# Self-attention stage of a decoder layer: the diagonal's transpose moved behind the scores, values and expansion one step later

## The chip, the cores and the metric

The program runs on one core of one Trainium2 chip. The metric is device time in microseconds (us) from the start to the end of one execution. The median of three timed runs is compared. A profile of one further execution shows every instruction of the engines: TensorE (PE, with its weight loads as PEld), VectorE (DVE), ScalarE (ACT), GpSimd (POOL), and the DMA queue that SyncE (SP) issues.

## What is computed

A decoder layer in float32 on x of 32 batches x 100 tokens x 256: self-attention, cross-attention with a context of 361 tokens, and an expert layer, each followed by a residual sum and a layer norm. The change touches self-attention alone, the first of three stages that run one after another. Cut to what matters:

```
scores = einsum('nbsd,nbSd->nbsS', K, Q) / sqrt(64)      # 16 heads of 64
scores = triu(scores); scores = where(scores == 0, -inf, scores)
attn   = softmax(scores, axis=-1)
v_down = einsum('nbss,nbsd->nbsd', attn, x @ WV_down)    # only attn's diagonal is used
delta  = mean(einsum('nbsd,nde->nbse', v_down, WV_up), axis=0)
x1     = layernorm(x + (x + delta))
```

Only the diagonal of the softmax is used: each token's value vector is scaled by the weight of the token for itself, its "share".

## The kernel before

**Tiling.** The 32 batches are taken in 8 groups (g) of 4, that is 400 tokens. In a group the 16 heads are taken as 8 chunks (c) of 2, that is 128 rows of Q, K or V. One step n = 8g + c is one chunk of one group; there are 64. A float32 product of Q, K, V or of the expansion is made of three passes with the operands split into a high and a low part.

**Order of the work.** Nothing is planned at run time. Each engine runs the same loop over positions, and `run(engine, [(lag, part), ...])` writes out, for each position p, the parts in the order of the list, each for step p - lag. So an engine's order is fixed, and an instruction that waits holds all behind it on its engine. Engines meet through semaphores only.

**Parts of a step**, with the lag that each has before the change:

- PE, in this order: `turn_shares` (4, L241: transposes the 100 x 8 shares to 8 x 100), `project_qk` (0, L214: 12 matmuls), `score` (1, L233: 8 matmuls in two halves), `values` (4, L214: 6 matmuls into the only bank `v_ps`), `expand` (7, L259: 12 matmuls into the group's sum).
- ACT: `share_copy` (4, L294: the transposed shares out of PSUM), `evacuate` (0, L274 and L278: q and k out of PSUM), `exps` (2, L286: 8 exponentials with row sums), `values_hi` (5, L317: high part of the scaled values), and once per group `next_tokens_hi` (L299, at chunk 4).
- POOL: `pick` (2, L331: multiplies the exponentials by the identity), `values_lo` (6, L337: low part of the scaled values), and once per group `inverse_root` (8, L342).
- DVE: once per group `add_up` (8, L393), then `scale_values` (5, L384: values times shares), `mask` (1, L357, L363, L367: mask and row maximum), `shares` (3, L373, L374, L378: diagonal over sum), once per group `statistics` (8, L402 to L408), `normalize` (9, L415) and `next_tokens_lo` (L422, at chunk 5).
- SP: `spread` (4): writes the 8 x 100 shares to DRAM (L185), waits, and reads them back spread over 2 x 64 partitions (L188, two DMAs) into `shareT`. Once per group a load of x (L176), a load of turned x (L162) and a store of the result (L180).

**Waits around the change.** `turn_shares` waits for `share_ready` of its step. `values` waits until `v_ps` is scaled for the step before (`v_scaled`). `scale_values` waits for the spread shares, for its values, and, since `vT` has two buffers, for `values_lo` of two steps before (`vT_split`). `values_hi` and `values_lo` wait for `expand` of two steps before. `score` waits until `mask` has read the score banks of the step before. `shareT`, `share_rows` and the DRAM strip `shares` have two buffers each.

Of the kernel before, what the change touches and what calls it, by code (L numbers as in the profile page):

```python
# [13 lines left out]
F32 = mybir.dt.float32  # L14
# [4 lines left out]
ALU = mybir.AluOpType  # L19
# [3 lines left out]
B, S, E = 32, 100, 256  # L23
# [4 lines left out]
N1, D1 = 16, 64  # L28
C1 = N1 * D1 // 128
GB = 4  # L30
G1 = B // GB
GS = GB * S
# [33 lines left out]
def self_attention(nc, io):  # L66
# [11 lines left out]
    with ExitStack() as ctx:  # L78
# [5 lines left out]
        share_ps, v_ps = bank[4], bank[5]  # L84
# [19 lines left out]
        inv = sb("a_inv", [S, 2, GB])  # L104
        share = sb("a_share", [S, 2, 2 * GB])
        share_rows = sb("a_share_rows", [2 * GB, 2, S])
        shareT = sb("a_shareT", [128, 2, GS])
        vT = sb("a_vT", [128, 2, GS])
        vT_hi, vT_lo = (sb(f"a_vT_{half}", [128, 2, GS], F32R) for half in ("hi", "lo"))
        x_nat = sb("a_x_nat", [S, GB, E])  # L110
# [15 lines left out]
        exp_done, diag_ready, sums_ready, share_ready = (sem(n) for n in ("a_exp_done", "a_diag_ready", "a_sums_ready", "a_share_ready"))  # L126
        rows_ready, rows_evac, rows_out, v_ready, v_scaled = (sem(n) for n in (
            "a_rows_ready", "a_rows_evac", "a_rows_out", "a_v_ready", "a_v_scaled"))
        shareT_in = [sem(f"a_shareT_in{p}") for p in range(2)]
        vT_hi_made, vT_split = sem("a_vT_hi_made"), sem("a_vT_split")  # L130
        delta_steps, added, stats_done, var_ready, rstd_ready, x1_ready = (
            sem(n) for n in ("a_delta_steps", "a_added", "a_stats_done", "a_var_ready", "a_rstd_ready", "a_x1_ready"))
# [12 lines left out]
        def run(eng, stages):  # L145
            positions = schedule(stages)
            positions(0, 0)
            positions(1, 1)
            with eng.Fori(1, G1 // 2) as pair:
                for u in range(2):  # L150
                    positions(2 * pair + u, u)
            positions(G1, 0)
            positions(G1 + 1, 1)
# [3 lines left out]
        @block.sync  # L157
        def _(sp):
            def load_turned(g):

                wait(sp, x_split, g)
                sp.dma_start(x_raw[:, :, :], io["xT"][:, :, bass.ds(g * GS, GS)]).then_inc(xT_in, 16)  # L162

            load_turned(0)
            sp.dma_start(w[0][:, :, :], io["wq"]).then_inc(w_in[0], 16)
            sp.dma_start(w[1][:, :, :], io["wk"]).then_inc(w_in[1], 16)
            sp.dma_start(below[:, :], io["below"]).then_inc(consts_in, 16)
            sp.dma_start(ident[:, :], io["ident"]).then_inc(consts_in, 16)
            sp.dma_start(w[2][:, :, :], io["wv"]).then_inc(w_in[2], 16)
            sp.dma_start(wu[:, :, :], io["wu"]).then_inc(w_in[3], 16)  # L170
            x_of = io["x"].rearrange("(g b) s e -> g s b e", b=GB)
            x1_of = io["x1"].rearrange("(g b s) e -> g s b e", b=GB, s=S)

            def load(g):
                wait(sp, added, GB * g)
                sp.dma_start(x_nat[:, :, :], x_of[g]).then_inc(x_in, 16)  # L176

            def store(g):
                sp.wait_ge(x1_ready, g + 1)
                sp.dma_start(x1_of[g], y[:, :, :]).then_inc(x1_out, 16)  # L180

            def spread(g, c, n, u):

                sp.wait_ge(rows_evac, n + 1)
                sp.dma_start(io["shares"][c % 2], share_rows[:, c % 2, :]).then_inc(rows_out, 16)  # L185
                sp.wait_ge(rows_out, 16 * n + 16)
                for h in range(2):
                    sp.dma_start(shareT[64 * h:64 * h + 64, c % 2, :].rearrange("p (b s) -> p b s", b=GB),  # L188
                                 io["shares"][c % 2].rearrange("(b h) s -> h b s", h=2)[h].partition_broadcast(D1)).then_inc(shareT_in[c % 2], 16)

            def later_load_turned(g, c, n, u):
                if c == 0:
                    load_turned(g + 1)

            def later_load(g, c, n, u):
                if c == 7 and not (isinstance(g, int) and g == 0):
                    load(g)

            def earlier_store(g, c, n, u):
                if c == C1 - 1:  # L200
                    store(g)

            load(0)
            run(sp, [(4, spread), (0, later_load_turned), (0, later_load), (9, earlier_store)])
            sp.wait_ge(x1_out, 16 * G1)

        @block.tensor
        def _(pe):
            def project(i, ps, c, u):

                cols = slice(128 * c, 128 * c + 128)
                for j, (half, x) in enumerate(((w_hi[i], x_hi), (w_lo[i], x_hi), (w_hi[i], x_lo))):
                    for k in range(KE):
                        last = pe.matmul(ps[:, 0:GS], half[:, k, cols], x[:, u, k, :],  # L214
                                         start=(j == k == 0), stop=(j == 2 and k == KE - 1))
                return last

            def project_qk(g, c, n, u):
                if c == 0:
                    pe.wait_ge(x_split, g + 1)  # L220
                for i, ps, ready, evac in ((0, q_ps, q_ready, q_evac), (1, k_ps, k_ready, k_evac)):
                    if isinstance(n, int) and n == 0:
                        pe.wait_ge(w_split, i + 1)
                    wait(pe, evac, n)
                    project(i, ps, c, u).then_inc(ready, 1)

            def score(g, c, n, u):
                pe.wait_ge(q_evac, n + 1)
                pe.wait_ge(k_evac, n + 1)
                for i in range(2):  # L230
                    wait(pe, masked, 2 * n - 1 + i)
                    for b in (2 * i, 2 * i + 1):
                        last = pe.matmul(score_ps[i][0:S, 2 * S * (b % 2):2 * S * (b % 2) + 2 * S],  # L233
                                         kT[:, c % 2, S * b:S * b + S], q_blk[:, c % 2, b].rearrange("p h s -> p (h s)"),
                                         start=True, stop=True)
                    last.then_inc(scores_ready, 1)

            def turn_shares(g, c, n, u):
                pe.wait_ge(share_ready, n + 1)
                wait(pe, rows_evac, n)  # L240
                pe.transpose(share_ps[0:2 * GB, 0:S], share[:, c % 2, :], ident[0:S, 0:S]).then_inc(rows_ready, 1)  # L241

            def values(g, c, n, u):
                if isinstance(n, int) and n == 0:
                    pe.wait_ge(w_split, 3)
                wait(pe, v_scaled, n)
                project(2, v_ps, c, u).then_inc(v_ready, 1)

            def expand(g, c, n, u):
                pe.wait_ge(vT_split, n + 1)  # L250
                if isinstance(n, int) and n == 0:
                    pe.wait_ge(w_split, 4)
                if c == 0:
                    wait(pe, added, GB * g)
                for b in range(GB):

                    cols = slice(S * b, S * b + S)
                    for j, (v, half) in enumerate(((vT_hi, wu_hi), (vT_lo, wu_hi), (vT_hi, wu_lo))):
                        last = pe.matmul(delta_ps[b // 2][0:S, E * (b % 2):E * (b % 2) + E], v[:, c % 2, cols],  # L259
                                         half[:, c, :], start=(c == j == 0 and b % 2 == 0), stop=(c == C1 - 1 and j == 2),  # L260
                                         skip_group_check=True)
                last.then_inc(delta_steps, 1)

            pe.wait_ge(consts_in, 32)
            run(pe, [(4, turn_shares), (0, project_qk), (1, score), (4, values), (7, expand)])

        @block.scalar
        def _(act):
# [30 lines left out]
                act.activation(x_hi[:, u], x_raw[:, :, :], ACT.Copy).then_inc(x_hi_made, 1)  # L299

            def next_tokens_hi(g, c, n, u):
                if c == 4:
                    tokens_hi(g + 1, 1 - u)

            def weights_hi(i):
# [14 lines left out]
            weights_hi(0)  # L320
            weights_hi(1)
            act.wait_ge(half_set, 2)
            run(act, [(4, share_copy), (0, evacuate), (2, exps), (5, values_hi), (0, next_tokens_hi), (0, later_weights_hi)])

        @block.gpsimd
        def _(pool):
# [18 lines left out]
            pool.wait_ge(half_set, 1)  # L345
            pool.memset(q_blk[:, :, :, :, :], 0.0).then_inc(half_set, 1)
            pool.wait_ge(consts_in, 32)
            run(pool, [(2, pick), (6, values_lo), (8, inverse_root)])

        @block.vector  # L350
        def _(dve):
# [26 lines left out]
                dve.tensor_tensor(share[:, c % 2, :], flat(top), flat(inv), ALU.mult).then_inc(share_ready, 1)  # L378

            def scale_values(g, c, n, u):  # L380
                dve.wait_ge(shareT_in[c % 2], 16 * (n - c % 2) + 32)
                dve.wait_ge(v_ready, n + 1)
                wait(dve, vT_split, n - 1)
                dve.tensor_tensor(vT[:, c % 2, :], v_ps[:, 0:GS], shareT[:, c % 2, :], ALU.mult).then_inc(v_scaled, 1)  # L384

            def add_up(g, c, n, u):
                if c < C1 - 1:
# [34 lines left out]
                dve.tensor_tensor(x_lo[:, u], x_raw[:, :, :], raw(x_hi[:, u]), ALU.subtract).then_inc(x_split, 1)  # L422

            def next_tokens_lo(g, c, n, u):
                if c == 5:
                    tokens_lo(g + 1, 1 - u)

            def weights_lo(i):
# [4 lines left out]
            def later_weights_lo(g, c, n, u):  # L433
                if isinstance(n, int) and n in (2, 4):
# [3 lines left out]
            weights_lo(0)  # L438
            weights_lo(1)
            dve.wait_ge(consts_in, 32)  # L440
            run(dve, [(8, add_up), (5, scale_values), (1, mask), (3, shares), (8, statistics), (9, normalize), (0, next_tokens_lo),
                      (0, later_weights_lo)])


# [905 lines left out]
def decoder_layer(nc, io, phases="abc"):  # L1350


    with ExitStack() as ctx:
# [3 lines left out]
                io[name] = nc.dram_tensor(name, (rows, cols), F32).ap()  # L1357

        if "shares" not in io:
            io["shares"] = nc.dram_tensor("shares", (2, 2 * GB, S), F32).ap()  # L1360

        if "a" in phases:
            self_attention(nc, io)
# [106 lines left out]
```

## Time and profile before

| | us |
|---|---|
| median of three runs | 1638.54 (1637.36 to 1639.28) |
| the profiled execution's own time | 1640.57 |
| its span, first to last instruction | 1638.7 |
| PE busy in it | 1421.5 (87%) |
| DVE busy | 1052.1 (64%) |
| ACT busy | 719.5 (44%) |
| POOL busy | 541.0 (33%) |

The three stages follow one another. Self-attention takes the time to about 559 us, cross-attention and the experts the rest. The shares of the whole span therefore say little about the first stage; its own windows, waits and timeline have to be read. All times of rows are us from the start of the span unless marked ns.

### The profile page before, as it was taken

What the parts mean: (1) busy time and instruction counts of PE and PEld (TensorE: products, weight loads), DVE (VectorE), ACT (ScalarE), POOL (GpSimd) and SP (SyncE); (2) the same over time, 40 slices, a digit from 0 to 9 for tenths busy, and PEclk for the clock granted to TensorE, in tenths of its full rate; (3) what the DMA queues carried; (4) which work ended last, traced back from release to release, by engine and by line L of the source; (5) the groups of instructions that cost most, each with busy time, mean ns of one, the idle gap of its engine ahead of it and who ended that gap; (6) DMA issues with size and microseconds to landing.
All of it is one profiled execution on the core that took longest, in us unless ns stands there. A gap on an engine that the chain in (4) does not pass through costs nothing. (4 is left out here: it accounts for less than half of the span.)

```text
span 1638.7 us, 33838 instructions
## 1 busy us (share of the span) xinstructions
PE 1421.5 (87%) x10594; PEld 1209.5 (74%) x10595; DVE 1052.1 (64%) x2485; ACT 719.5 (44%) x2193; POOL 541.0 (33%) x483
## 2 busy tenths in 40 slices
PE   5787778777877489999999999999999827999997
PEld 5677777777777478888888888888888615777775
DVE  5667767677677267777777777777777532444443
ACT  6566666666666134444444444444444301222221
POOL 2233433334334433432344323443233220222222
PEclk9999999999999789999999999999999958999999
DMA  3112112112121311211111110111111033100100
GB/s 141 35 27 57 47 36 56 36 46 55 26 56 39 92 42 60 67 49 47 42 51 51 49 46 26 51 51 49 47 42 35 12 96 133 31 29 29 32 29 13
DMA packets 74859, 80.13 MB, mean 49 GB/s; under 512 B 43625, under 2 KB 64585, under 8 KB 74282
## 3 DMA queue, kind: packets, MB, share of 16 engines
q1 hardware_dynamic: 69530, 64.71, 14.3%
q0 software_dynamic: 3968, 7.63, 1.5%
q10 hardware_dynamic: 1296, 7.01, 1.3%
q8 instruction: 29, 0.48, 0.1%
q14 instruction: 36, 0.29, 0.1%
HBM read 66.84 MB, written 12.99 MB: 49 GB/s over the span
## 5 line engine op out<-in xcount | busy, mean ns | idle before, releaser
L829 ACT ACTIVATE down<-b_bank 120x300 f32<-120x300 f32 (+3 forms) x384 | 194.1, 506 | 274.1 <-PE b_bank L726 270.1
L970 DVE TENSOR_REDUCE b_neg_max<-b_bank 125x1 f32<-125x361 f32 (+1 forms) x416 | 213.2, 529 | 103.7 <-PE b_bank L708 103.4
L644 POOL TENSOR_TENSOR b_q_hi<-b_qT_hi,b_block_of 96x500 fp32r<-96x500 f32 (+1 forms) x96 | 109.1, 1161 | 444.7 <-DVE b_qT_hi L912 444.7
L331 POOL TENSOR_TENSOR a_diag<-a_probs,a_ident 100x800 f32<-100x800 f32 x64 | 122.6, 1915 | 330.9 <-ACT a_probs L286 330.9
L286 ACT ACTIVATE a_probs<-a_scores,a_neg_max 100x100 f32<-100x100 f32 x512 | 185.6, 366 | 0.0
L1186 PE MATMUL c_bank<-gate_up,c_x_T 128*128 x512 | 160.0, 466 | 0.6 <-ACT c_x_T L1236 0.6
L708 PE MATMUL b_bank<-b_k_hi,b_q_hi 97*125 97x362 f32 (+1 forms) x416 | 143.0, 347 | 2.7 <-DVE b_neg_max L970 1.6
L726 PE MATMUL b_bank<-b_q_hi,b_k_hi 98*120 98x300 f32 (+3 forms) x384 | 143.2, 373 | 0.2
L357 DVE SCALAR_TENSOR_TENSOR a_dead<-a_bank,a_below 100x400 f32<-100x400 f32 x128 | 73.4, 574 | 96.9 <-PE a_bank L233 90.7
L1186 PEld LDWEIGHTS c_bank<-gate_up,c_x_T 128*128 128x128 f32 x512 | 96.3, 193 | 50.1 <-issue 3.7
L726 PE MATMUL b_bank<-b_q_hi,b_k_lo 98*120 98x300 f32 (+3 forms) x384 | 132.5, 345 | 0.0
L726 PE MATMUL b_bank<-b_q_lo,b_k_hi 98*120 98x300 f32 (+3 forms) x384 | 132.3, 345 | 0.0
L241 PE MATMUL a_bank<-a_ident,a_share 100*8 100x100 f32 x64 | 16.0, 251 | 109.5 <-DVE a_share L378 109.5
L644 POOL TENSOR_TENSOR b_q_lo<-b_qT_lo,b_block_of 96x500 fp32r<-96x500 f32 (+1 forms) x96 | 103.6, 1102 | 0.0
L233 PE MATMUL a_bank<-a_q_blk,a_kT 128*100 128x200 f32 x512 | 98.1, 335 | 0.0
L1342 DVE TENSOR_TENSOR c_hidden<-c_gate,c_bank 128x352 f32<-128x352 f32 x64 | 33.4, 521 | 99.8 <-PE c_bank L1186 99.8
L286 ACT ACTIVATION_READ_ACCUMULATOR a_probs<-a_scores,a_neg_max 100x1 f32 x512 | 97.0, 190 | 0.0
L241 PEld LDWEIGHTS a_bank<-a_ident,a_share 100*8 100x8 f32 x64 | 5.3, 83 | 124.1 <-DVE a_share L378 112.6
L738 PE MATMUL b_bank<-down 120*32 120x100 f32 (+1 forms) x3072 | 92.7, 253 | 0.0
L1154 POOL TENSOR_TENSOR c_rstd<-c_veps,c_half 128x1 f32<-128x1 f32 x32 | 18.1, 567 | 225.4 <-DVE c_veps L1322 225.4
L274 ACT ACTIVATE a_q_blk<-a_bank 64x400 f32<-64x400 f32 x128 | 63.9, 499 | 62.0 <-PE a_bank L214 61.1
L1209 PE MATMUL c_bank<-down,c_h_T 128*128 x384 | 88.3, 379 | 1.5 <-DVE c_h_T L1334 1.5
(185 smaller groups left out, 3573.6 us busy)
## 6 DMA issues: line engine op xcount, KB each, us to landing
a_shareT<-shares SPq DMA_DIRECT2D x128, 100.0 KB, 2.9
down<-in_ctxT SPq DMA_DIRECT2D x32, 362.0 KB, 3.0
gate_up<-in_gate_up SPq DMA_DIRECT2D x15, 704.0 KB, 5.6
gate_up<-x SPq DMA_DIRECT2D x64, 100.0 KB
down<-in_down ACTq DMA_DIRECT2D x8, 768.0 KB, 9.5
c_x_tile<-sorted SPq DMA_DIRECT2D x32, 128.5 KB, 2.1
a_x_raw<-in_xT SPq DMA_DIRECT2D x9, 400.0 KB, 3.8
a_x_nat<-in_x SPq DMA_DIRECT2D x8, 400.0 KB
```

The lines of the kernel that those rows point to most:

```text
L233: last = pe.matmul(score_ps[i][0:S, 2 * S * (b % 2):2 * S * (b % 2) + 2 * S], kT[:, c % 2, S * b:S * b + S], q_blk[:, c % 2, b].rearrange( ...
L286: last = act.activation(probs[:, c % 2, i, b, :], scores[:, c % 2, i, b, :], ACT.Exp, bias=neg_max[:, c % 2, i, b:b + 1], accum_out=total[ ...
L331: pool.tensor_tensor(diag[:, c % 2].rearrange("s i b t -> s (i b) t"), probs[:, c % 2].rearrange("s i b t -> s (i b) t"), eye, ALU.mult).t ...
L357: dve.scalar_tensor_tensor(out=dead[:, i], in0=sc, scalar=0.0, in1=low, op0=ALU.is_equal, op1=ALU.max).then_inc(dead_found, 1)
L644: pool.tensor_tensor(cols, raw(q[:, part, :]).unsqueeze(1).to_broadcast([PR, n, S]), block_of[:, h0:h0 + n].unsqueeze(2).to_broadcast([PR, ...
L708: pe.matmul(stream_ps[t % 3][0:w, 0:SC], q_hi[0:MASK_ROW + 1, p, col:col + w], k_hi[0:MASK_ROW + 1, p, part, :], start=True, stop=True).th ...
L726: last = pe.matmul(exp_ps[e % 2][0:n, 0:w], k[0:MAX_ROW + 1, p, part, c0:c0 + n], q[0:MAX_ROW + 1, p, col:col + w], start=(i == 0), stop=( ...
L738: last = pe.matmul(o_ps[32 * q:32 * q + 32, S * quad:S * quad + S], v[0:n, p, j, h, :], probs[0:n, j, S * h:S * h + S], start=(j == 0), st ...
L829: act.activation(probs[0:n, j, col:col + w], exp_ps[e % 2][0:n, 0:w], ACT.Exp).then_inc(exp_done, 1)
L970: dve.tensor_reduce(neg_max[0:w, t:t + 1], stream_ps[t % 3][0:w, 0:S2], AX_X, ALU.max, negate=True).then_inc(max_done, 1)
L1186: last = pe.matmul(ps[h][:, 0:QF], x_T[:, p, k, :], gu[:, bass.ds(x, 1), k, cols].rearrange("p a f -> p (a f)"), start=(k == 0), stop=(k = ...
L1209: last = pe.matmul(y_ps[:, 0:E], h_T[:, c, :], dn[:, bass.ds(x, 1), c, :].rearrange("p a e -> p (a e)"), start=(c == 0), stop=(c == FC - 1))
```

## The change

The transpose of the shares moves on PE from the head of a position to the place behind the scores, with its lag of 4 kept. `values` goes from lag 4 to 5 and `expand` from 7 to 8; all that follows them goes one position later too: `scale_values` 5 to 6, `values_hi` 5 to 6, `values_lo` 6 to 7, `add_up` and `statistics` 8 to 9, `normalize` 9 to 10, `inverse_root` 8 to 9, the store 9 to 10, the load of x from lag 0 to 1. ACT copies the transposed shares behind the exponentials instead of at the head. The high and low parts of the next group's tokens are made one position later (at chunks 5 and 6). As the spread shares now live one position longer, `shareT` and the DRAM strip have four buffers instead of two, with a semaphore each. The number and the shapes of the instructions stay as they were.

```diff
-        shareT = sb("a_shareT", [128, 2, GS])
+        shareT = sb("a_shareT", [128, 4, GS])
-        shareT_in = [sem(f"a_shareT_in{p}") for p in range(2)]
+        shareT_in = [sem(f"a_shareT_in{p}") for p in range(4)]
...
-                sp.dma_start(io["shares"][c % 2], share_rows[:, c % 2, :]).then_inc(rows_out, 16)
+                sp.dma_start(io["shares"][c % 4], share_rows[:, c % 2, :]).then_inc(rows_out, 16)
...
-            run(sp, [(4, spread), (0, later_load_turned), (0, later_load), (9, earlier_store)])
+            run(sp, [(4, spread), (0, later_load_turned), (1, later_load), (10, earlier_store)])
...
-            run(pe, [(4, turn_shares), (0, project_qk), (1, score), (4, values), (7, expand)])
+            run(pe, [(0, project_qk), (1, score), (4, turn_shares), (5, values), (8, expand)])
...
-                if c == 4:
+                if c == 5:
                     tokens_hi(g + 1, 1 - u)
...
-            run(act, [(4, share_copy), (0, evacuate), (2, exps), (5, values_hi), (0, next_tokens_hi), (0, later_weights_hi)])
+            run(act, [(0, evacuate), (2, exps), (4, share_copy), (6, values_hi), (0, next_tokens_hi), (0, later_weights_hi)])
...
-            run(pool, [(2, pick), (6, values_lo), (8, inverse_root)])
+            run(pool, [(2, pick), (7, values_lo), (9, inverse_root)])
...
-                dve.wait_ge(shareT_in[c % 2], 16 * (n - c % 2) + 32)
+                dve.wait_ge(shareT_in[c % 4], 8 * (n - c % 4) + 32)
...
-                if c == 5:
+                if c == 6:
                     tokens_lo(g + 1, 1 - u)
...
-            run(dve, [(8, add_up), (5, scale_values), (1, mask), (3, shares), (8, statistics), (9, normalize), (0, next_tokens_lo),
+            run(dve, [(9, add_up), (6, scale_values), (1, mask), (3, shares), (9, statistics), (10, normalize), (0, next_tokens_lo),
                       (0, later_weights_lo)])
```

## Rows read from the trace of the kernel before

**Rows 1.** Windows view, steady part of stage one: busy us (xinstructions), clock, DMA.
```profile
76.00:520.00 444.00, 353.60 (x2136) 337.71 (x2137) 318.10 (x667) 288.93 (x1158) 169.80 (x116) 0.99 0.18 43
```
**Rows 2.** Waits view, 60 to 530 us: waiter, releaser, total us, times, longest.
```profile
PE a_bank L241 <- DVE a_share L378: 95.4, 58, 1.9
...
DVE a_vT L384 <- POOL a_vT_lo L337: 34.0, 31, 1.1
```
**Rows 3.** Timeline, weight loads of one position: start, us, engine, line, operation, [idle before].
```profile
303.89 0.08 PEld L241 LDWEIGHTS a_bank<-a_ident,a_share 100*8 100x8 f32 x1 [1.85 <-DVE a_share L378]
...
306.08 1.36 PEld L233 LDWEIGHTS a_bank<-a_q_blk,a_kT 128*100 128x100 f32 x8
307.44 0.36 PEld L214 LDWEIGHTS a_bank<-a_x_hi,a_wv_hi 128*128 128x128 f32 x2
...
309.89 0.17 PEld L259 LDWEIGHTS a_bank<-a_wu_lo,a_vT_hi 128*100 128x100 f32 x1
...
311.91 0.08 PEld L241 LDWEIGHTS a_bank<-a_ident,a_share 100*8 100x8 f32 x1 [1.85 <-DVE a_share L378]
```
**Rows 4.** Timeline, DVE in the same position.
```profile
304.94 0.57 DVE L384 TENSOR_TENSOR a_vT<-a_bank,a_shareT 128x400 f32<-128x400 f32 x1 [1.11 <-POOL a_vT_lo L337]
307.13 1.25 DVE L357 SCALAR_TENSOR_TENSOR a_dead<-a_bank,a_below 100x400 f32<-100x400 f32 x2 [1.62 <-PE a_bank L233]
...
311.40 0.45 DVE L378 TENSOR_TENSOR a_share<-a_top,a_inv 100x8 f32<-100x8 f32 x1
```
**Rows 5.** Timeline, ACT and POOL around the same position.
```profile
303.77 1.04 POOL L337 TENSOR_TENSOR a_vT_lo<-a_vT,a_vT_hi 128x400 fp32r<-128x400 f32 x1
...
304.26 0.24 ACT L294 ACTIVATE a_share_rows<-a_bank 8x100 f32<-8x100 f32 x1 [0.59 <-PE a_bank L241]
...
305.45 1.01 ACT L274 ACTIVATE a_q_blk<-a_bank 64x400 f32<-64x400 f32 x2 [0.95 <-PE a_bank L214]
...
309.95 1.88 POOL L331 TENSOR_TENSOR a_diag<-a_probs,a_ident 100x800 f32<-100x800 f32 x1 [5.14 <-ACT a_probs L286]
```
**Rows 6.** Timeline, DVE and POOL: operations beside each other, and a share alone.
```profile
311.78 0.98 DVE L422 TENSOR_TENSOR a_x_lo<-a_x_raw,a_x_hi 128x800 fp32r<-128x800 f32 x1
311.79 1.88 POOL L337 TENSOR_TENSOR a_vT_lo<-a_vT,a_vT_hi 128x400 fp32r<-128x400 f32 x1
...
313.80 0.57 DVE L384 TENSOR_TENSOR a_vT<-a_bank,a_shareT 128x400 f32<-128x400 f32 x1 [1.05 <-POOL a_vT_lo L337]
...
529.44 0.17 DVE L378 TENSOR_TENSOR a_share<-a_top,a_inv 100x8 f32<-100x8 f32 x1
```
**Rows 7.** Timeline, DVE at a group's end: sum, statistics, next operation, normalize alone.
```profile
319.79 1.40 DVE L393 SCALAR_TENSOR_TENSOR a_y<-a_x_nat,a_bank 100x256 f32<-100x256 f32 x4
...
327.81 1.39 DVE L402 BATCH_NORM_STATS2 a_stats<-a_y 100x6 f32<-100x256 f32 x4
...
329.97 0.57 DVE L384 TENSOR_TENSOR a_vT<-a_bank,a_shareT 128x400 f32<-128x400 f32 x1
...
529.53 1.38 DVE L415 TENSOR_SCALAR a_y<-a_y,a_mv,a_rstd 100x256 f32<-100x256 f32 x4
```
**Rows 8.** Timeline, transposes at the heads of positions 9, 32, 33 and 64.
```profile
77.47 0.08 PEld L241 LDWEIGHTS a_bank<-a_ident,a_share 100*8 100x8 f32 x1 [1.83 <-DVE a_share L378]
...
261.98 0.08 PEld L241 LDWEIGHTS a_bank<-a_ident,a_share 100*8 100x8 f32 x1 [1.92 <-issue]
...
271.71 0.08 PEld L241 LDWEIGHTS a_bank<-a_ident,a_share 100*8 100x8 f32 x1 [1.90 <-DVE a_share L378]
...
522.89 0.08 PEld L241 LDWEIGHTS a_bank<-a_ident,a_share 100*8 100x8 f32 x1 [1.85 <-DVE a_share L378]
```
**Rows 9.** Timeline, first transpose (position 4) and the last large weight split.
```profile
32.52 0.33 PE L241 MATMUL a_bank<-a_ident,a_share 100*8 100x100 f32 x1 [5.33 <-DVE a_share L378]
...
42.22 2.28 DVE L431 TENSOR_TENSOR a_wu_lo<-a_wu,a_wu_hi 128x2048 fp32r<-128x2048 f32 x1
```
**Rows 10.** Timeline, DVE: the last scaling of values in the stage.
```profile
548.82 0.57 DVE L384 TENSOR_TENSOR a_vT<-a_bank,a_shareT 128x400 f32<-128x400 f32 x1 [6.04 <-DMA a_shareT<-shares]
```

More of the change, by code:

```diff
@@ L184, in spread @@
                 sp.wait_ge(rows_evac, n + 1)
-                sp.dma_start(io["shares"][c % 2], share_rows[:, c % 2, :]).then_inc(rows_out, 16)
+                sp.dma_start(io["shares"][c % 4], share_rows[:, c % 2, :]).then_inc(rows_out, 16)
                 sp.wait_ge(rows_out, 16 * n + 16)
                 for h in range(2):
-                    sp.dma_start(shareT[64 * h:64 * h + 64, c % 2, :].rearrange("p (b s) -> p b s", b=GB),
-                                 io["shares"][c % 2].rearrange("(b h) s -> h b s", h=2)[h].partition_broadcast(D1)).then_inc(shareT_in[c % 2], 16)
+                    sp.dma_start(shareT[64 * h:64 * h + 64, c % 4, :].rearrange("p (b s) -> p b s", b=GB),
+                                 io["shares"][c % 4].rearrange("(b h) s -> h b s", h=2)[h].partition_broadcast(D1)).then_inc(shareT_in[c % 4], 16)
             def later_load_turned(g, c, n, u):
@@ L380, in scale_values @@
             def scale_values(g, c, n, u):
-                dve.wait_ge(shareT_in[c % 2], 16 * (n - c % 2) + 32)
+                dve.wait_ge(shareT_in[c % 4], 8 * (n - c % 4) + 32)
                 dve.wait_ge(v_ready, n + 1)
                 wait(dve, vT_split, n - 1)
-                dve.tensor_tensor(vT[:, c % 2, :], v_ps[:, 0:GS], shareT[:, c % 2, :], ALU.mult).then_inc(v_scaled, 1)
+                dve.tensor_tensor(vT[:, c % 2, :], v_ps[:, 0:GS], shareT[:, c % 4, :], ALU.mult).then_inc(v_scaled, 1)
             def add_up(g, c, n, u):
@@ L1359, in decoder_layer @@
         if "shares" not in io:
-            io["shares"] = nc.dram_tensor("shares", (2, 2 * GB, S), F32).ap()
+            io["shares"] = nc.dram_tensor("shares", (4, 2 * GB, S), F32).ap()
         if "a" in phases:
```

## The prediction

> **What bounds the kernel now.** The page's shares cover three stages, so I read the first stage alone. The windows view of its steady part [rows 1] shows five engines and none full: over 444 us, or 54.8 positions of 8.1 us, PE is busy 353.6, DVE 318.1 (5.8 per position), ACT 288.9 (5.3), POOL 169.8 (3.1). No engine bounds it, so a chain must. The waits view names it [rows 2]: PE waits 58 times, 95.4 us in all, for DVE's share before the transpose. The timeline of one position (37) closes the loop. Call t the moment when PE can begin q and k, 303.97, right behind the transpose at 303.89. The weight loads [rows 3] show PE at work from 303.89 to 310.06 (309.89 and 0.17), then idle 1.85 us until the next transpose at 311.91: a period of 8.02 us, of which 6.17 are work. The transpose stands at the head, so q, k and the scores behind it start late, and the next shares need those scores: the scores reach DVE at t + 3.16 [rows 4], the mask, the maxima and the share take until 311.85 (4.72 us), PE goes on at 311.91. So one position of DVE and half a position of PE stand in one ring.
>
> A second ring has the same length. ACT begins q at t + 1.48; its evacuations and exponentials end when POOL picks at 309.95, t + 5.98; the pick ends at t + 7.86 [rows 5]. DVE's share ends 0.02 us after it. The share took 0.45 us there [rows 4], and 0.17 where POOL was idle [rows 6], so it is held by POOL's pick though it reads nothing of it. That is worth some 0.3 us of the ring.
>
> On this hold the Trainium skill, SBUF — State Buffer, section "SBUF: two separate sides", says that VectorE and GpSimd share a pair of ports under an exclusive lock, taken by whichever starts first and held for the whole instruction, for VectorE operations with two SBUF inputs or in a 2-port mode. By that rule, the trace agrees: 0.45 against 0.17 us.
>
> **The change, part by part. Steady positions.** PE's transpose (lag 4) and the share that it needs (made by DVE at lag 3) keep their distance, but PE now does q, k and the scores of the position first. The share is ready at t + 1.7 of the new frame (7.88 less a period of 6.2), and PE comes to the transpose at t + 3.5 (2.11 for q and k, 1.36 for the scores [rows 3]). Slack 1.8, so the wait of 1.85 goes. The moved transpose still costs its 0.08. No instruction is added. What is late next, one by one:
> - PE itself: the sum of its loads, 6.17; by the starts of its matmuls a few hundredths more. I take 6.20.
> - DVE: scale, mask, maxima, share need about 5.2 (4.65 by starts, 0.5 for scale), plus group work; it fits.
> - ACT: 5.3 per position. The copy of the shares (0.24 [rows 5]) now stands behind the exponentials, in a gap where ACT waits for the end of the expansion anyway: nothing. The next q is due 0.6 after ACT is free.
> - The spread starts some 5.7 us later in its position, but is read one position later, and the exponentials no longer stand behind it. In frames of 6.2 the copy is at t + 6, the spread shares are there some 5.5 us on (the tail row's way from transpose to scale is 543.1 to 548.82 [rows 10], 5.7 with the copy), about t + 11.7; they are needed at t + 15.2. With four buffers nothing is overwritten. Slack 3.5, less 2 where a store lies ahead.
> - POOL's chain into `values`: pick ends t + 7.86, `values_lo` (1.04) ends t + 8.86, scale runs to t + 9.56 (304.94 and 0.57 stand at that distance from the frame before), PE can start `values` at t + 9.62. PE wants it at 6.20 + 3.55 = t + 9.75. Slack only 0.13; it would bound a period of 6.07. This cover is the thinnest: each 0.1 us by which the chain is longer than I read it beyond that costs 0.1 per position.
>
> **Group work on DVE** uses up this slack, so PE stalls at `values`:
> - `next_tokens_lo`: it runs right when `values_lo` wants to start; `values_lo` then takes 1.88 instead of 1.04 and scale ends 0.84 later (313.80 against t + 8.97) [rows 6]. Stall 0.84 - 0.13 = 0.71.
> - `add_up` (1.33 by starts [rows 7]) ahead of scale, on a DVE already 0.8 late: scale ends at t + 3.84, stall 0.35.
> - `statistics` (327.81 to 329.97, 2.16 [rows 7]) behind the shares: in that position share ends at t + 8.89 (held by `values_lo`), statistics end near 11.0, scale 11.5. PE wants it at 6.55 + 3.55 = 10.1: stall 1.5.
> - `normalize`, 1.3 without POOL beside it [rows 7], ends at t + 10.65 and scale at 11.2, PE (late itself) wants it at 7.7 + 3.55 = 11.25: nothing.
>
> From position 9 (77.47) to 64 (522.89) there are 55 positions in 445.4 us [rows 8]. New: 55 x 6.20 = 341.0; 7 token splits x 0.71 = 5.0; 6 group ends x 1.85 = 11.1; together 357.1. **Saved 88.3 us.** A half-clock stretch (1.2 GHz granted) in one position made it 9.73 instead of 8.02 (261.98 to 271.71 [rows 8]); PE was idle 1.92 before it. Two such lie in these 55 positions; I leave 0 to 3 to either kernel, so ±4 us.
>
> **Head.** The first transpose, position 4, stays at 32.52, where it waits 5.33 us for the first share [rows 9]. But q, k and scores (3.5 us) now run inside this wait. From there DVE is the bound: mask to share 4.65 and the split of the last weights 2.2 (42.22, 2.28 [rows 9]) to 39.4; 4.65 to 44.0; scale, mask to share and token split, 0.5 + 4.65 + 0.9, to 50.1; 5.15 to 55.2; scale 0.5, then PE's values and expansion 2.6, so position 9 starts near 58.3. It was 77.47. **Saved 19.2**; part is PE at half clock in that stretch before, so 12 to 21.
>
> **Tail.** The last scaling at 548.82 waits 6.04 us for its spread shares [rows 10]. Spreads of the last steps can overlap more, but the extra position, the last group's sum ahead of the last mask and the store in SP's queue take most of it back: I count 24.7 us from position 64 to it, against 25.9. **Saved 1.5**, between -3 and 8. The end behind it is the same work.
>
> Sum: 88.3 + 19.2 + 1.5 = 109.0. The profiled execution took 1640.6, its span 1638.7 and 1.9 around it; 1640.6 - 109.0 = 1531.6. It is 2.0 above the median, so **1529.5 us**, a ratio of 1.071. Stages two and three are untouched.
>
> **Rivals.**
> - *A handoff binds each position* (`values` behind POOL's chain, a hop of 0.1 that I read too short, or ACT): period 6.5 to 6.9 instead of 6.2, which swallows part of the group stalls: 55 x 0.3 to 0.7 = +16 to +38, so 1546 to 1568. For it: slack 0.13 only, and DVE waits 34 us for `values_lo` already [rows 2]. Against: every hop is read from one ring that runs at these distances.
> - *Stalls are absorbed* (PE floor all through): 16 less and up to 4 from head or clock: 1510 to 1514. Against: DVE's group work, 6.5 us, comes in three lumps and only one step is buffered.
> - *Slower: POOL loses the ports.* With DVE denser, pick and `values_lo` could both be held. The row has 0.84 for one held `values_lo` [rows 6]; were the pick stretched alike (by 1.88) too, the chain into `values` grows from 9.62 to 12.34 and the period is 12.34 - 3.55 = 8.8: 55 x (8.8 - 8.1) = +38, head gain gone: about 1677. It decides for slower from a growth of 2.0 us (8.1 + 3.55 - 9.62). Against: of DVE's steady operations only the tiny share shows a hold; the masks and maxima ran beside the pick at its usual 1.88. The page named above gives the same bound for operations with two SBUF inputs, and by its rule masks that read PSUM and one SBUF tensor do not take part.
> - *The change doesn't free the ring:* were the share needed in the same position, the period would stay near 8.1, or be above it: 1638. Lags 3 and 4 speak against it.
>
> **Numbers.** Forecast 0.66 (1514 to 1545), handoff 0.18, absorbed 0.08, slower 0.04, no change 0.02, and 0.02 for a gain under 70 us by something unnamed. The range takes in the handoff and the absorbed case: 1511 to 1566. What a measurement can tell from no change is about 0.2%. Faster 0.94, same 0.02, slower 0.04.
>
> **What would show it.** Right: PE's wait for L378 gone from the steady part; starts of successive transposes 6.2 apart, with one of 6.9 and two or three longer at a group's end; PE's remaining waits before L214 `values`, released by DVE's L384; position 9 near 58 and the stage ending near 450. The position period beyond 6.3 in plain positions would show the handoff; `values_lo` or pick above their 1.04 and 1.88 the ports; waits of L384 for the spread DMA an error in the spread's slack. Wrong altogether: a wait before L241 that stays.

## The result, and the profile after

The changed kernel takes 1530.46 us (median of four, 1529.56 to 1530.82) against 1638.14 (four runs): ratio 0.934, 95% interval 0.9325 to 0.9358. The forecast was 1529.5 us in a range of 1511 to 1566. The profiled execution took 1530.35 us and its span is 1528.5, which is 110.2 us less than the span before.

The windows view of the changed kernel, steady part; columns as in [rows 1]:

```profile
58.00:409.00 351.00, 341.77 (x2137) 329.18 (x2137) 308.03 (x662) 281.17 (x1155) 172.32 (x116) 1.00 0.23 55
```

Nearly the same instructions as in [rows 1] (2137 matmuls against 2136) now pass in 351 us instead of 444. PE is busy 341.8 of them (97%): it has become the bound.

The waits view, 60 to 450 us, with part of the tail; the last line answers to the first of [rows 2]:

```profile
DVE a_vT L384 <- POOL a_vT_lo L337: 36.1, 33, 1.1
...
PE a_bank L214 <- DVE a_vT L384: 17.4, 23, 2.9
...
PE a_bank L241 <- DVE a_share L378: 0.4, 1, 0.4
```

The wait for the share before the transpose was 95.4 us in 58 waits and is gone but for one of 0.4 us. In its place stands the wait of `values` for the scale of the step before, in 23 positions only.

Weight loads of a plain position (transposes of positions 44 and 45), answering to [rows 3]:

```profile
286.98 0.09 PEld L241 LDWEIGHTS a_bank<-a_ident,a_share 100*8 100x8 f32 x1
287.14 0.30 PEld L214 LDWEIGHTS a_bank<-a_x_hi,a_wv_hi 128*128 128x128 f32 x2
...
289.64 0.31 PEld L214 LDWEIGHTS a_bank<-a_x_hi,a_wq_hi 128*128 128x128 f32 x2
...
291.75 1.36 PEld L233 LDWEIGHTS a_bank<-a_q_blk,a_kT 128*100 128x100 f32 x8
293.11 0.09 PEld L241 LDWEIGHTS a_bank<-a_ident,a_share 100*8 100x8 f32 x1
```

No line has an idle time in brackets. From transpose to transpose it is 6.13 us, and 6.13 to 6.17 in all plain positions. At a group's end the transposes of positions 39 to 43 stand 6.90, 6.39, 6.69 and 6.64 apart, 2.0 us over four plain ones. In each, `values` waits for the scale; the same view:

```profile
255.17 0.30 PEld L214 LDWEIGHTS a_bank<-a_x_hi,a_wv_hi 128*128 128x128 f32 x2 [0.86 <-DVE a_vT L384]
...
261.55 0.30 PEld L214 LDWEIGHTS a_bank<-a_x_hi,a_wv_hi 128*128 128x128 f32 x2 [0.34 <-DVE a_vT L384]
...
268.22 0.30 PEld L214 LDWEIGHTS a_bank<-a_x_hi,a_wv_hi 128*128 128x128 f32 x2 [0.62 <-DVE a_vT L384]
...
274.88 0.30 PEld L214 LDWEIGHTS a_bank<-a_x_hi,a_wv_hi 128*128 128x128 f32 x2 [0.59 <-DVE a_vT L384]
```

The marks of the stage: position 9 begins with q and k, position 64 with the scores, and the last scale is the one to set beside [rows 10].

```profile
59.12 0.31 PEld L214 LDWEIGHTS a_bank<-a_x_hi,a_wq_hi 128*128 128x128 f32 x2
...
412.46 1.30 PEld L233 LDWEIGHTS a_bank<-a_q_blk,a_kT 128*100 128x100 f32 x8
```

```profile
439.95 0.57 DVE L384 TENSOR_TENSOR a_vT<-a_bank,a_shareT 128x400 f32<-128x400 f32 x1 [3.21 <-DMA a_shareT<-shares]
```

| part | before | after | saved | forecast |
|---|---|---|---|---|
| head, to position 9 | 77.5 | 59.1 | 18.4 | 19.2 |
| positions 9 to 64 | 445.4 | 353.3 | 92.1 | 88.3 |
| tail, position 64 to the last scale | 25.9 | 27.5 | -1.6 | 1.5 |
| to the last scale | 548.8 | 440.0 | 108.9 | 109.0 |

Of the 110.2 us of span, 108.9 are saved before the last scale.

### The profile page after: what moved, and what is told of

Read it like the earlier page. It is cut to its first block and busy times, and to the rows that moved or that the text cites. A ratio compares the mean times of both kernels' runs of the same rounds, so it can differ in the third digit from the quotient of the medians.

```text
span 1528.5 us, 33838 instructions
## 1 busy us (share of the span) xinstructions
PE 1405.4 (92%) x10594; PEld 1198.0 (78%) x10595; DVE 1047.0 (68%) x2485; ACT 710.9 (47%) x2193; POOL 543.2 (36%) x483
## 5 line engine op out<-in xcount | busy, mean ns | idle before, releaser
L708 PEld LDWEIGHTS b_bank<-b_k_hi,b_q_hi 97*125 97x125 f32 (+1 forms) x416 | 77.0, 186 | 17.1 <-issue 8.7
L1209 PE MATMUL c_bank<-down,c_h_T 128*128 x384 | 88.3, 380 | 1.5 <-DVE c_h_T L1334 1.5
L233 PEld LDWEIGHTS a_bank<-a_q_blk,a_kT 128*100 128x100 f32 x512 | 85.0, 166 | 3.3 <-issue 1.4
L738 PEld LDWEIGHTS b_bank<-down 120*32 120x32 f32 (+1 forms) x3072 | 64.4, 109 | 27.9 <-ACT down L829 14.5
L976 DVE RECIPROCAL down<-b_bank 128x400 f32<-128x400 f32 x32 | 84.8, 2651 | 1.6 <-PE b_bank L749 1.6
```

The lines of the kernel that those rows point to most:

```text
L708: pe.matmul(stream_ps[t % 3][0:w, 0:SC], q_hi[0:MASK_ROW + 1, p, col:col + w], k_hi[0:MASK_ROW + 1, p, part, :], start=True, stop=True).th ...
L738: last = pe.matmul(o_ps[32 * q:32 * q + 32, S * quad:S * quad + S], v[0:n, p, j, h, :], probs[0:n, j, S * h:S * h + S], start=(j == 0), st ...
L976: dve.reciprocal(inv, misc_ps[:, 0:4 * S]).then_inc(inv_ready, 1)
L1209: last = pe.matmul(y_ps[:, 0:E], h_T[:, c, :], dn[:, bass.ds(x, 1), c, :].rearrange("p a e -> p (a e)"), start=(c == 0), stop=(c == FC - 1))
```

## The experiments

All ratios are to the kernel before, timed beside each run (medians of 1635.5 to 1639.9 us). The theory is that of the prediction: a ring through the share is opened, PE becomes the bound, and a chain from the exponentials to `values` lies just beneath it.

**Order alone.** The transpose goes behind the scores and ACT's copy behind the exponentials; lags and buffers stay those of before.

```diff
-            run(pe, [(4, turn_shares), (0, project_qk), (1, score), (4, values), (7, expand)])
+            run(pe, [(0, project_qk), (1, score), (4, turn_shares), (4, values), (7, expand)])
...
-            run(act, [(4, share_copy), (0, evacuate), (2, exps), (5, values_hi), (0, next_tokens_hi), (0, later_weights_hi)])
+            run(act, [(0, evacuate), (2, exps), (4, share_copy), (5, values_hi), (0, next_tokens_hi), (0, later_weights_hi)])
```

> The kernel before with the transpose behind the scores and ACT's copy behind the exponentials, but values, expansion and all behind them at their old lags (4, 7) and with two share buffers. My theory: the wait before the transpose goes, but the spread shares now come too late. The copy starts at t + 6.0, from copy to scale the tail showed 4.9 us, so scale starts at t + 10.9, ends at t + 11.5, and values can start at t + 11.55, which is 3.55 behind the next frame: period 8.0, so 1625 to 1645 us, with VectorE's L384 waiting for the DMA of the shares in nearly every position. Rival, the order alone brings the gain and the later lag is only room: 1530 to 1540 us.

Measured: 1579.56 us, ratio 0.964 (0.961 to 0.968). Both ranges, mine and the rival's, were missed. Waits view, 60 to 420 us:

```profile
DVE a_vT L384 <- DMA a_shareT<-shares: 77.5, 44, 3.1
...
PEld a_bank L214 <- DVE a_vT L384: 51.8, 41, 2.5
```

The mechanism is as expected: the scale waits for the spread shares in 44 positions, and `values` behind it. Its price is not: the transposes of positions 9 and 64 are 393.5 us apart, 7.15 per position and not 8.0. About half of the positions come in pairs of a long one (7.6 to 8.1) and a short one (6.1 to 6.3); most others lie between. I come back to this below. The order alone brings 58 of the 108 us; the later lag, with the two more buffers, takes the wait for the spread shares out of the way and brings the rest.

**Lag alone.** Values, expansion and the four buffers as in the changed kernel, transpose and copy at the head.

```diff
-            run(pe, [(0, project_qk), (1, score), (4, turn_shares), (5, values), (8, expand)])
+            run(pe, [(4, turn_shares), (0, project_qk), (1, score), (5, values), (8, expand)])
...
-            run(act, [(0, evacuate), (2, exps), (4, share_copy), (6, values_hi), (0, next_tokens_hi), (0, later_weights_hi)])
+            run(act, [(4, share_copy), (0, evacuate), (2, exps), (6, values_hi), (0, next_tokens_hi), (0, later_weights_hi)])
```

> The changed kernel with the transpose back at the head of a position on TensorE and the copy back at the head on ScalarE; values and expansion keep the later lags and the four buffers. My theory: the ring through DVE's share and the head transpose is as before, period 8.02 us, 1636 to 1648 us, and TensorE waits for L378 before L241 in each position. Rival, the later lag brings a good part of the gain by itself: below 1600 us.

Measured: 1641.36 us (ten runs, 1633.62 to 1653.38), ratio 1.003 (1.001 to 1.006), plain positions 8.01 to 8.03 us. Waits view, 60 to 530 us, beside [rows 2]:

```profile
PE a_bank L241 <- DVE a_share L378: 95.7, 57, 3.4
```

The ring stands, as expected; a longer pipeline by itself brings nothing.

**ACT's copy at the head.** The changed kernel, with only the copy moved back.

```diff
-            run(act, [(0, evacuate), (2, exps), (4, share_copy), (6, values_hi), (0, next_tokens_hi), (0, later_weights_hi)])
+            run(act, [(4, share_copy), (0, evacuate), (2, exps), (6, values_hi), (0, next_tokens_hi), (0, later_weights_hi)])
```

> The changed kernel, but ScalarE copies the transposed shares at the head of its position, as before the change. My theory: the copy waits for a transpose that now comes at t + 3.5, and q, k, the exponentials, POOL's pick and low part and the scale stand behind it: copy at 3.87, q at 4.06, exponentials from 5.5 to 8.5, pick to 10.5, low part to 11.5, scale to 12.1, values at 12.2, which is 3.6 behind the next frame: period 8.6, 1640 to 1660 us, no faster than the kernel before. Rival, the copy's place costs only its own quarter of a us: 1530 to 1545 us.

Measured: 1602.59 us, ratio 0.979 (0.977 to 0.982). Waits view, 60 to 420 us:

```profile
ACT a_share_rows L294 <- PE a_bank L241: 108.2, 47, 3.8
```

A quarter of a us of work, moved to the other end of ACT's position, is worth 72 us, as q, k and the exponentials queue behind its wait. But again the time is less than I worked out, outside both ranges: the transposes of positions 9 and 64 are 421.3 us apart, 7.66 per position and not 8.6.

**Two banks for the values.**

```diff
-        share_ps, v_ps = bank[4], bank[5]
+        v_ps = [bank[4], bank[5]]
+        share_ps = bank[1][:, GS:GS + S]
...
                     wait(pe, evac, n)
+                    if i == 1:
+                        wait(pe, rows_evac, n - 4)
...
+                pe.wait_ge(k_evac, n + 5 if not isinstance(n, int) else min(n + 5, C1 * G1))
...
-                wait(pe, v_scaled, n)
-                project(2, v_ps, c, u).then_inc(v_ready, 1)
+                wait(pe, v_scaled, n - 1)
+                project(2, v_ps[c % 2], c, u).then_inc(v_ready, 1)
...
```

> The changed kernel with two PSUM banks for the values, so that values need not wait for the scale of the step before (the transposed shares move into the free columns of k's bank, with waits that order the two). My theory: the waits of values for the scale are the whole difference between 8 plain positions of 6.15 and a group of 51.2 us, so some 2.0 us per group go, 14 to 17 in all: 1513 to 1518 us, with all positions at 6.15 to 6.2. Rival, DVE's group work is a bound of its own and the stalls only move to another wait (scores or transpose): 1526 to 1531 us.

Measured: 1516.51 us (1514.57 to 1517.62), ratio 0.926 (0.924 to 0.928), so 14 us less than the changed kernel, as expected. Windows view, columns as in [rows 1]:

```profile
60.00:400.00 340.00, 338.30 (x2145) 329.97 (x2143) 304.92 (x666) 283.80 (x1162) 172.92 (x117) 1.00 0.24 57
```

PE is busy 99.5% of this window. The steps of a group's end are gone: from position 9 to 63 the transposes stand 6.03 to 6.20 us apart in all but two positions (7.33 and 7.32, from 31 to 32 and from 47 to 48, where the engines' loop turns; see the last section). This version beats both kernels, and with it the stage has reached PE's own work. It shows that the stalls came from the single bank: DVE's group work is as before and no longer stops PE.

**The share's hold by POOL, in the kernel before.** The diagonal sum goes to PSUM, so that L378 reads only one tensor from SBUF.

```diff
-        top = sb("a_top", [S, 2, GB])
+        top = share_ps[0:S, 128:128 + 2 * GB].rearrange("s (i b) -> s i b", i=2)
...
                 wait(dve, share_ready, n)
+                wait(dve, rows_evac, n)
...
```

> The kernel before with one edit: the diagonal sum lies in PSUM (free columns of the share bank, ordered by a wait) instead of SBUF, so that the small product of L378 reads one tensor from SBUF and one from PSUM. My theory, L378 is held by POOL's pick because both read SBUF through a shared pair of ports: it falls from 0.45 to about 0.17 us, the ring from 8.02 to 7.74, 57 positions x 0.28 = 16 us, 1619 to 1626 us. Rival, the 0.45 us have another cause (the wait for the reciprocal, write latency): L378 stays at 0.45 and the time at 1638 us.

Measured: 1613.27 us, ratio 0.987 (0.985 to 0.989). Timeline, DVE, then POOL, of this kernel:

```profile
305.78 0.17 DVE L378 TENSOR_TENSOR a_share<-a_bank,a_inv 100x8 f32<-100x8 f32 x1
```

```profile
304.32 1.87 POOL L331 TENSOR_TENSOR a_diag<-a_probs,a_ident 100x800 f32<-100x800 f32 x1 [4.11 <-ACT a_probs L286]
```

The share now ends at 305.95, while the pick runs on to 306.19. All 64 shares take 0.165 to 0.168 us (before: up to 0.69), and plain positions went from 8.02 to 7.73: the 0.3 us of the second ring. The time is below the 1619 to 1626 us that I expected: the gain is 22 to 25 us where I had 16, since the steady part also has neither of the two slow positions of the kernel before (9.73 and 9.55 us, below), and its position 9 begins 3.2 us earlier.

**The same edit in the changed kernel.** The edited lines are the same:

```diff
-        top = sb("a_top", [S, 2, GB])
+        top = share_ps[0:S, 128:128 + 2 * GB].rearrange("s (i b) -> s i b", i=2)
...
```

> The same edit on the changed kernel. TensorE bounds the plain positions, so nothing goes there. My theory: at a group's end L378 took 0.59, 0.25 and 0.97 us, held by POOL, and DVE has no slack there; without the holds the three stalls of values behind it (0.22, 0.56, 0.48) shrink by about 1.2 us per group together, 8 us in all: 1520 to 1526 us. Rival, the holds are hidden and the stalls come from the group work alone: 1529 to 1531 us.

Measured: 1525.32 us, ratio 0.933 (0.932 to 0.935), 5 us less than the changed kernel and at the slow end of what was expected. The intervals of the two kernels' ratios overlap (0.9325 to 0.9358 for the changed one); the traces tell them apart, with 348.6 us instead of 351.9 between the transposes of positions 9 and 64. The steps at the group's end (positions 39 to 43) went from 6.90, 6.39, 6.69, 6.64 to 6.84, 6.18, 6.64, 6.50, 0.46 us in all where I had 1.2. The hold counts, but less: the share's end moved by more than the stall did, and L384 now waits longer for `values_lo` (47.2 us up to 420, 36.1 before the edit), which I take for the reason; no run tests it.

**An idle fill on POOL between pick and low part**, 0.43 us each.

```diff
                                    probs[:, c % 2].rearrange("s i b t -> s (i b) t"), eye, ALU.mult).then_inc(diag_ready, 1)
+                pool.memset(idle[:, :], 0.0).then_inc(idle_set, 1)
...
```

> The changed kernel with one idle fill of 128 x 400 on POOL between pick and low part in each position, an estimated 0.4 us (2.66 us for 3072 columns). My theory: the chain exponentials, pick, low part, scale, values has less than 0.1 us of slack, so a plain position grows by about the length of the fill, some 45 positions x 0.35 = 16 us: 1541 to 1555 us. Rival, the chain has room (the slack is in POOL's idle time of 3.2 us per position): 1530 to 1533 us.

Measured: 1533.3 us (1530.47 to 1536.07), ratio 0.937 (0.935 to 0.939): near no change, outside what I expected and just above the rival's range (room in the chain). The trace shows that the rival is not right either: plain positions of 6.15 turned into pairs of 6.14 and 6.39, 12.53 us for two. The chain did bind, at about a third of my price (0.12 us per position, where I had 0.35).

**The fill on the kernel with two banks**, both edits together.

```diff
-        share_ps, v_ps = bank[4], bank[5]
+        v_ps = [bank[4], bank[5]]
...
+                pool.memset(idle[:, :], 0.0).then_inc(idle_set, 1)
...
```

> The same fill on the kernel with two banks for the values. My theory: values no longer stand behind the scale of the step before, so the chain has a position more of room and the fill is hidden: within 3 us of the kernel with two banks. Rival, the fill costs wherever it stands: 15 us more than the kernel with two banks.

Measured: 1521.1 us, ratio 0.931 (0.929 to 0.933): 4.6 more than with two banks. Plain positions stay at 6.14 to 6.16, so there the fill is hidden; it shows at the group's end (6.52, 6.58, 6.57 and a short 5.97), where DVE is late and PE waits for the share before the transpose (9.4 us in 11 waits up to 420 us). Neither forecast is quite met; it is 1.6 us above the bound of mine.

**A fill of 1.4 us**, to settle the price of a longer chain.

```diff
-        idle = sb("a_idle", [128, 400])
+        idle = sb("a_idle", [128, 1600])
```

> The changed kernel with an idle fill of 128 x 1600 on POOL between pick and low part in each position; the fill of 400 columns took 0.43 us, one of 3072 columns elsewhere in the trace 2.66, so about 1.4 us. Theory after the first runs: a late scale stops TensorE in the middle of a position, behind q, k and scores, so each stop is paid back in the next chain, which starts later by it; the chain spans two positions and each us of it costs half a us per position. With the small fill two positions took 12.53 us; 1.0 us more gives 13.5, that is 6.8 per position: 1555 to 1572 us. Rival, my prediction's rule, each us of the chain beyond its slack costs a full us per position: period 7.5, 1595 to 1610 us.

Measured: 1558.16 us, ratio 0.950 (0.948 to 0.953), inside the theory's range. Lines view, POOL, 60 to 420 us, and two stops of `values` in the weight loads:

```profile
L335 POOL MEMSET a_idle<- 128x1600 f32 x53 | 76.1, 1436 | 0.0
```

```profile
165.38 0.09 PEld L242 LDWEIGHTS a_bank<-a_ident,a_share 100*8 100x8 f32 x1
166.09 0.30 PEld L215 LDWEIGHTS a_bank<-a_x_hi,a_wv_hi 128*128 128x128 f32 x2 [0.63 <-DVE a_vT L387]
...
172.07 0.09 PEld L242 LDWEIGHTS a_bank<-a_ident,a_share 100*8 100x8 f32 x1
173.09 0.30 PEld L215 LDWEIGHTS a_bank<-a_x_hi,a_wv_hi 128*128 128x128 f32 x2 [0.93 <-DVE a_vT L387]
```

Later pairs of positions take 6.68 and 6.85 us, 13.5 together, as worked out. From the small fill to the large one the chain grows by 1.00 us (0.43 to 1.44) and a position by 0.50 (12.53 to 13.53 for two). So a chain that is longer by 1 us costs half a us per position. The reason, as I work it out, is the place of the wait. The chain starts in one position (its q) and ends at `values` of the next. A stop s at `values` makes PE's position 6.15 + s long, and the next `values` is then wanted at 6.15 + s + 3.55 after the chain's start, plus its own stop: a chain of length C gives 9.70 + 2s = C. Read backwards, the small fill gives C = 9.93 (s = 0.115) and the large one 10.93 (s = 0.615), both 9.50 without the fill: the chain is 0.1 us shorter than the 9.62 that I read, and the first 0.2 us of a fill cost nothing, which is why the small one alone looked like a third of my price. The same rule gives 7.1 for the order alone (C = 11.55; measured 7.15) and 7.4 for the copy at the head (C = 12.2; measured 7.66). Both measured values hold the group ends, and both C are my estimates from before the runs, so these two agree only roughly.

## Why the prediction was right, and where it was not

- **The bound and the ring**: right. The wait for L378 went, PE took over as bound, and the wait that came next was the one named, L214 behind L384. Both rings are shown by runs: without the new order there is no gain (lag alone), and the share's hold by POOL is worth 0.3 us per position. Plain positions of 6.15 us rule out the rival of a handoff that binds each position, and the stalls at the group ends the one of absorbed stalls.
- **Plain positions**: 6.20 forecast, 6.15 measured; 55 x 0.05 = 2.8 us of the 92.1 saved.
- **Group work**: 0.71, 0.35, 1.5 and 0 forecast; 0.75, 0.24, 0.54 and 0.49 over a plain position measured, 2.0 instead of 2.6 together. Mis-sized is the term of `statistics`: I let the share there be held by `values_lo` to t + 8.9, but it slipped in right at the end of the pick and took 0.25 us. The hold came one position later, where I had nothing: the share took 0.97 us beside `values_lo`, and `normalize` behind it made `values` wait 0.59. In all I had 16.1 us for the group work, with seven splits of tokens where positions 9 to 64 hold six; 12.1 were measured. Two turns of the loop (last section) cost 2.3 that the sum did not have, and 0.7 more in these positions is not traced. The timeline, DVE:

```profile
265.41 0.25 DVE L378 TENSOR_TENSOR a_share<-a_top,a_inv 100x8 f32<-100x8 f32 x1
...
272.08 0.97 DVE L378 TENSOR_TENSOR a_share<-a_top,a_inv 100x8 f32<-100x8 f32 x1
272.97 1.37 DVE L415 TENSOR_SCALAR a_y<-a_y,a_mv,a_rstd 100x256 f32<-100x256 f32 x4
```

- **Head**: 58.3 forecast for position 9, 59.1 measured. As the prediction said, part of the gain is the clock: the granted clock was 0.52 over 30 to 36 us and 0.81 to 0.83 over 50 to 69 before, and 1.00 over 30 to 59 after. How large a part is not shown.
- **Tail**: the sign was wrong, +1.5 forecast, -1.6 measured. From position 64 to the last transpose it is 18.5 us (20.2 before), but from that transpose to the last scale 8.95 instead of 5.72. The write of the shares to DRAM takes long in both kernels when it stands behind the group's store: 4.1 us after (428.36 to 432.49), 3.7 before (531.29 to 534.98), where 1.2 is usual. Before, the last spread began long after it, at 544.16. Now the last copy is ready at 432.05, the spread waits in SP's queue until 433.77, and its own write takes 2.6 us. My sum had the store in the queue, but not this meeting. Timeline, SP, after and then before:

```profile
428.00 0.32 SPq L180 DMA_DIRECT2D x<-a_y  x1
428.36 0.40 SPq L185 DMA_DIRECT2D shares<-a_share_rows  x1
432.49 1.24 SPq L188 DMA_DIRECT2D a_shareT<-shares  x2
433.77 0.50 SPq L185 DMA_DIRECT2D shares<-a_share_rows  x1
436.36 1.23 SPq L188 DMA_DIRECT2D a_shareT<-shares  x2
```

```profile
531.29 0.40 SPq L185 DMA_DIRECT2D shares<-a_share_rows  x1
534.98 1.24 SPq L188 DMA_DIRECT2D a_shareT<-shares  x2
```

  `normalize` was held too, 3.76 us beside POOL's last pick and a `values_lo`, where it takes 1.37 alone; the pick took its usual 1.89. What that cost was not tried apart. Timeline, DVE:

```profile
424.20 3.76 DVE L415 TENSOR_SCALAR a_y<-a_y,a_mv,a_rstd 100x256 f32<-100x256 f32 x4
```

- **The cover beneath the bound**: this step failed. I wrote that each 0.1 us of the chain beyond its slack costs 0.1 per position, and let a growth of 2.0 us decide for slower. The fills show half that price: the mistake was to leave out that a stop at `values` puts off the next chain's start as well. So the growth would have to be 4.0: with C = 9.70 + 2s and s = 8.1 - 6.15, C is 13.6 against 9.6. The port rival as I priced it (C = 12.34) would give s = 1.3 and 7.5 us per position, still faster than before. Its chance was overstated; the forecast didn't rest on it.
- The closeness of 1529.5 to 1530.5 is partly luck: the steady part brought 3.8 us more than forecast, the head and tail 3.9 less, and 1.3 of the span came after the last scale. Against these stand the 2.0 us that I took off because the profiled execution lay above the median before; after the change it lies 0.1 below it.

## What to carry to other kernels

Where no engine is full, look for the instruction at the head of an in-order queue that waits for the newest result, and ask whether the same result could be used later in the same round; move the consumer of its result (here ACT's copy) out of the head as well, or the wait only changes engines. A wait in the middle of a round costs less per us than a wait at its head if the chain behind it starts anew after the stop: write the recurrence over two rounds before pricing it. When the ring is open, the next gain is in whatever single buffer the new bound waits for, here one PSUM bank worth 14 us.

## What the runs showed of the hardware

- A DVE operation of 8 columns takes 0.17 us where POOL is idle, and up to 0.97 us in the rows above when it reads two tensors from SBUF while POOL runs; with one of the two in PSUM it took 0.165 to 0.168 in all 64 cases. By the rule of the Trainium skill, SBUF — State Buffer, section "SBUF: two separate sides" (an exclusive lock on the pair of ports, for VectorE operations with two SBUF inputs or in a 2-port mode, whole instruction), the second input's place should decide, and these runs agree. `normalize` reads one tensor and was held as well, 3.76 us for four of them beside POOL against 1.37; that fits the rule if these ran in a 2-port mode, which no row shows.
- At the turns of the engines' loop at positions 32 and 48, ACT stands still before its first instruction of the position. At 32 the profile shows no wait for it; at 48 it names PE's scores for 2.32 us, though the code waits there for scores of two steps before. Timeline, ACT:

```profile
208.44 1.01 ACT L274 ACTIVATE a_q_blk<-a_bank 64x400 f32<-64x400 f32 x2 [2.19 <-issue]
```

  In the changed kernel these turns cost time: from the transposes of positions 33 and 49 to the next it is 8.01 and 8.17 us, 1.3 to 1.5 more than at other groups' ends, and both group ends are 1.1 to 1.2 us longer in all. The granted clock is 1.00 there (209 to 219 us). In these two positions the share also took 1.60 and 1.76 us. With the order of before the same stand costs nothing: in the kernel before with its diagonal sum in PSUM, ACT stands 2.16 and 2.12 us at positions 32 and 48, and they take 7.83 and 7.78 us, as positions 24 and 40 do (7.78 and 7.80).
- The two slow positions of the kernel before are the clock's. They begin with the transposes of positions 32 (9.73 us) and 50 (9.55 us); the granted clock was 0.57 over 262 to 266 us and over 409 to 413. Position 50 is no turn of the loop, and position 48, a turn at clock 1.00, took 8.23 us, as positions 24 and 40 did (8.21 and 8.20). That is 1.5 to 1.7 us for each such stretch.
